# Four scan states per body: two of the four B products formed time-major, B rows by DMA, a paired x projection and a convolution on VectorE alone

**Profiler page.** How to read it: one execution, slowest core, us unless ns; L and a number is a source line. 1 busy time by engine, 2 the same in 40 slices (tenths; PEclk the granted TensorE clock), 3 DMA queues, 4 the chain that set the end, 5 groups by cost and what they waited for, 6 DMA issues and landing times.

```text
span 31543.0 us, 342901 instructions
## 1 busy us (share of the span) xinstructions
PE 24396.3 (77%) x66744; PEld 10981.2 (35%) x67608; DVE 25555.5 (81%) x20448; ACT 17334.0 (55%) x29528; POOL 21708.8 (69%) x11596
## 2 busy tenths in 40 slices
PE   7777777777777777777777777777777777777777
PEld 3333333333333333333333333333333333333333
DVE  8888888887888788888788878887878887888887
ACT  5555555555555555555555555555555555555555
POOL 7766666666766666666676666666667666666666
PEclk8999999999899999999989999999998999999999
DMA  1111111111111111111111111111111111111111
GB/s 52 43 44 44 44 44 44 44 44 41 51 44 44 44 43 44 44 44 44 41 51 44 44 44 44 44 44 44 44 40 52 44 44 44 44 44 44 44 44 41
DMA packets 686810, 1394.18 MB, mean 44 GB/s; under 512 B 77984, under 2 KB 78112, under 8 KB 675488
## 3 DMA queue, kind: packets, MB, share of 16 engines
q1 hardware_dynamic: 685472, 1377.64, 14.0%
HBM read 1364.74 MB, written 12.58 MB: 44 GB/s over the span
## 4 chain that ended last, share of the span: by engine, by line
issue 37%; DVE 23%; POOL 17%; PE 16%; ACT 4%; DVEq 1%; POOLq 1%; ACTq 0%; another core or an unknown queue 0%
DVE hb L839 12%; DVE hb L859 11%; PE ps L380 10%; POOL hb L1057 9%; PE ps L407 2%; POOL work L1000 2%; POOL u_w L991 2%; POOL hb L1024 2%; PE ps L355 2%; ACT y L617 1%; PE ps L373 1%; ACT a_side L661 1%; ACT ps L661 1%; POOL hb L1035 1%; POOL work L1040 1%
## 5 line engine op out<-in xcount | busy, mean ns | idle before, releaser
L1057 POOL TENSOR_TENSOR hb<-hb,crep 128x1536 f32<-128x1536 f32 x4608 | 15874.8, 3448 | 2573.4 <-DVE hb L859 2371.3
L380 PE MATMUL ps<-hb,cst 128*128 128x512 f32 x27648 | 14439.1, 664 | 3381.9 <-POOL hb L1057 1800.2
L661 ACT ACTIVATE ps<-work,a_neg 128x512 f32<-128x512 f32 x10368 | 7101.8, 686 | 4611.1 <-DVE hb L859 4611.1
L380 PEld LDWEIGHTS ps<-hb,cst 128*128 128x128 f32 x27648 | 5506.2, 209 | 9611.5 <-issue 7023.8
L859 DVE TENSOR_TENSOR_SCAN hb<-ps,carry,hb 128x512 f32<-128x512 f32 x5184 | 6270.2, 1265 | 86.4 <-DVE hb L839 21.9
L839 DVE TENSOR_TENSOR hb<-work,ps 128x1536 f32<-128x1536 f32 x3456 | 5973.7, 1728 | 156.2 <-POOL work L1040 156.2
L859 DVE TENSOR_TENSOR_SCAN hb<-ps,hb 128x512 f32<-128x512 f32 x5184 | 5956.5, 1204 | 94.6 <-ACT ps L661 76.0
L1024 POOL TENSOR_TENSOR hb<-xvp,win 128x1024 f32<-128x1024 f32 x216 | 562.0, 2621 | 3879.9 <-ACT xvp L542 3879.9
L859 DVE TENSOR_TENSOR_SCAN hb<-a_side,ps 128x512 f32<-128x512 f32 x1728 | 2063.5, 1213 | 1266.2 <-PE ps L373 1016.4
L859 DVE TENSOR_TENSOR_SCAN hb<-a_side,carry,ps 128x512 f32<-128x512 f32 x1728 | 2129.7, 1266 | 1106.3 <-PE ps L373 963.4
L661 ACT ACTIVATE a_side<-work,a_neg 128x512 f32<-128x512 f32 x3456 | 2345.4, 711 | 822.9 <-DVE hb L859 802.6
(11 more groups left out here) (128 smaller groups left out, 22964.7 us busy)
## 6 DMA issues: line engine op xcount, KB each, us to landing
crep<-c_rows SPq DMA_DIRECT2D x4608, 256.0 KB, 3.1
wout<-w_out SPq DMA_DIRECT2D x36, 1641.0 KB, 7.0
wscan<-w_scan SPq DMA_DIRECT2D x36, 1638.0 KB, 6.7
win<-w_in SPq DMA_DIRECT2D x36, 785.0 KB, 4.6
c_rows<-xd SPq DMA_DIRECT2D x144, 64.0 KB, 1.9
x<-x_in SPq DMA_DIRECT2D x4, 768.0 KB, 5.7
out<-x SPq DMA_DIRECT2D x4, 768.0 KB, 4.3
wscan<-w_tail SPq DMA_DIRECT2D x4, 756.5 KB, 4.0
```

Of the source, the lines that this page charges most:

```text
L380: mm = pe.matmul(ps[:, Y0 + d, :], ident, hb[:, m, d, :], start=start, stop=stop)
L661: nc.scalar.activation(to, delta(kh)[:, s % DT, :], ACT.Exp, scale=a_neg[:, bass.ds(k * N * DT + i * STEPS + s, 1)]).then_inc(exp_done, 1)
L1057: pool.tensor_tensor(hb[:, nn, :, :], hb[:, nn, :, :], spread_c(crep, nn), ALU.mult)\
```

**Timings so far.**

- median of three runs: 31573.47 us (31547.05 to 31612.56)
- profiled execution: its time, its span: 31544.86 us, 31543.0 us
- busy share of the span: VectorE, TensorE, GpSimd, ScalarE: 81%, 77%, 69%, 55%
- chain that ended last, by engine: issue 37%, VectorE 23%, GpSimd 17%, TensorE 16%, ScalarE 4%
- GpSimd's product with C (L1057), x4608: 3448 ns each
- scan step of VectorE (L859), SBUF or PSUM input: 1204 to 1266 ns each
- granted TensorE clock, mean: 0.906

**Computes.**

```python
DI, N, K = 384, 16, 4                       # channels, states, scan directions; L = 32 * 32 = 1024
xv, z = jnp.split(layer_norm(x) @ in_w, 2, axis=-1); z = silu(z)
xc = silu(depthwise_conv3x3(xv) + conv_b)
xs = [x0, x1, reversed x0, reversed x1]     # x0: by rows, x1: by columns, each (b, DI, L)
x_dbl = jnp.einsum('bkdl,kcd->bkcl', xs, xproj_w)          # 12 rows for dt, 16 of B, 16 of C
delta = softplus(jnp.einsum('bkrl,kdr->bkdl', dts, dt_w) + dt_b)
h = exp(d_t[..., None] * A) * h + (d_t * u_t)[..., None] * B_t[:, :, None, :]   # for each t
y_t = einsum('bkdn,bkn->bkd', h, C_t)                      # plus Ds * xs, then the directions are added
x = x + (layer_norm(y) * z) @ out_w
x = x + gelu(layer_norm(x) @ w1 + b1) @ w2 + b2
```

**Patch.** The time-major way is used for two of the four states of a body (states 1 and 3), with two buffers for the scaled copies and three slots for their exponentials; the VectorE product stays for states 0 and 2. The B rows of these come by a broadcast DMA, and ScalarE copies them into the PSUM bank that TensorE filled before; the three bf16 parts of the rows and their splitting are gone. The x projection computes two directions in one matmul (one in partitions 0 to 63, one in 64 to 127), so it has 12 matmuls a layer where there were 24. All nine taps of the convolution are on VectorE, and so are the last steps of the first softplus, which GpSimd did. The unit's first two buffers are doubled. TensorE's order in a body is new, and it adds the skip term y one tile a body in the first three bodies, where it added all three in the last.

```diff
-TURNED = BODY - 1
-PLAIN = BODY - 1
-FREE_T, SLOTS_T = DT, 2
+TURNED, PLAINS = (1, 3), (0, 2)
+PLAIN, TURNS = len(PLAINS), len(TURNED)
+FREE_T, SLOTS_T = TURNS * DT, DT
+FREE_U = 2
 TC = HALF // 128
 B_ROW, C_ROW = 32, 32 + N
-TAPS_V = 7
-CONV_V = TAPS_V + 1
-CONV_P = 1 + 2 * (8 - TAPS_V)
+CONV_V = 9
+KP = K // 2
...
-        xd = sb("xd", [128, K, L])
-        sq = xd
-        parts = sb("parts", [128, K, L], BF16)
+        xd = sb("xd", [128, KP, L])
...
+        sq = hb[:, :, :, :].rearrange("p q d l -> p (q d l)")[:, 0:DT * L].rearrange("p (d l) -> p d l", d=DT)
+        hpad = hb[:, :, :, :].rearrange("p q d l -> p (q d l)")[:, 0:DT * (L + 2)].rearrange("p (d l) -> p d l", d=DT)
...
+        brep = sb("brep", [128, PLAIN, HALF])
         bt = sb("bt", [128, K * NH * TC * N])
-        scaled = sb("scaled", [128, TC, DI])
+        scaled = sb("scaled", [128, TURNS, TC, DI])
         a_side = sb("a_side", [128, SLOTS_T, HALF])
...
-        u_e = sb("u_e", [128, DT, UC])
+        u_es = sb("u_e", [128, 2, DT, UC])
         u_w = sb("u_w", [128, DT, UC])
         u_l = sb("u_l", [128, DT, UC])
-        u_r = sb("u_r", [128, DT, UC])
+        u_rs = sb("u_r", [128, 2, DT, UC])
...
+                        sp.dma_start(rows_bc[k], x_rows(k, B_ROW, 2 * N)).then_inc(bc_stored, 16)
...
+                            def row(n):
+
+                                return rows_bc[k, bass.ds(n, 1), j * HALF:(j + 1) * HALF].to_broadcast([128, HALF])
+
                             for m in range(BODY):
+                                if m in PLAINS:
+                                    p = PLAINS.index(m)
+                                    sp.wait_ge(b_ready, gb * PLAIN + p + 1)
+                                    sp.sem_inc(space_seen, 1)
+                                    sp.dma_start(brep[:, p, :], row(i * BODY + m)).then_inc(b_copied[p], 16)
                                 sp.wait_ge(hc_done, gb * BODY + m + 1)
                                 sp.sem_inc(space_seen, 1)
-                                sp.dma_start(crep[:, m, :], c_rows[k, bass.ds(i * BODY + m, 1), j * HALF:(j + 1) * HALF]
-                                             .to_broadcast([128, HALF])).then_inc(c_copied[m], 16)
+                                sp.dma_start(crep[:, m, :], row(N + i * BODY + m)).then_inc(c_copied[m], 16)
...
-                        for k in range(K):
+                        for q in range(KP):
                             for j in range(NH):
-                                mm = pe.matmul(ps[:, k * NH + j, :], xproj[:, k, t, :], walk(xc[:, t, :], k % 2 == 1, j),
+                                mm = pe.matmul(ps[:, q * NH + j, :], xproj[:, q, t, :], walk(xc[:, t, :], q == 1, j),
...
-                    def row_b(kh, n, gd):
-                        pe.wait_ge(mult_done, gd + 1)
-                        pe.matmul(ps[:, BB, :], sel[:, bass.ds(n, 1), :].rearrange("p a m -> p (a m)"),
-                                  parts[:, stage(kh)[0], stage(kh)[1] * HALF:(stage(kh)[1] + 1) * HALF],
-                                  start=True, stop=True).then_inc(b_ready, 1)
...
-                    def turn_scaled(gb, d):
-
-                        s = TURNED * DT + d
+                    def turn_scaled(gb, t, d):
+
+                        s = TURNED[t] * DT + d
                         pe.wait_ge(scan_done, gb * STEPS + s + 1)
                         for c in range(TC):
                             if d == 0:
-                                pe.wait_ge(scaled_ready, gb * TC + c + 1)
-                            mm = pe.matmul(ps[:, A0 + s % FREE_A, c * 128:(c + 1) * 128], scaled[:, c, d * 128:(d + 1) * 128],
+                                pe.wait_ge(scaled_ready, (gb * TURNS + t) * TC + c + 1)
+                            mm = pe.matmul(ps[:, A0 + s % FREE_A, c * 128:(c + 1) * 128], scaled[:, t, c, d * 128:(d + 1) * 128],
                                            ident, is_transpose=True, start=c == 0, stop=c == TC - 1, skip_group_check=True)
                         mm.then_inc(b_turned, 1)
...
-                        row_b(kh, i * BODY + 1, gb * PLAIN + 1)
                         if follows:
                             accumulate(gb - 1, 2)
-                        row_b(kh, i * BODY + 2, gb * PLAIN + 2)
+                        for d in range(DT):
+                            turn_scaled(gb, 0, d)
                         if follows:
                             accumulate(gb - 1, 3, stop=first)
-                        if last:
-                            _, j, by_columns, _ = stage(kh)
-                            pe.wait_ge(y_ready, it * DT + DT)
-                            pe.wait_ge(y_evac, ONE + it * (KH * DT) + kh * DT)
-                            for d in range(DT):
-                                pe.matmul(ps[:, Y0 + d, :], ident, walk(y[:, d, :], by_columns, j), start=False, stop=False)
-                        if first:
-                            pe.wait_ge(y_evac, ONE + it * (KH * DT) + kh * DT)
-                            if kh == 0:
-                                pe.wait_ge(turn_ready, it * BODIES_L + BODIES)
-                        accumulate(gb, 0, start=first)
-                        if not last:
-                            row_b(kh, (i + 1) * BODY, gb * PLAIN + 3)
-                        elif kh + 1 < KH:
-                            row_b(kh + 1, 0, gb * PLAIN + 3)
-                        turn_scaled(gb, 0)
                         on_kh, on_i = (kh + 2, 0) if last else (kh + 1, i + 1)
                         if on_kh < KH:
                             pe.wait_ge(turn_ready, it * BODIES_L + BODIES + kh * BODIES + i)
                             unit(on_kh, on_i)
-                        turn_scaled(gb, 1)
-                        turn_scaled(gb, 2)
+                        if first:
+                            pe.wait_ge(y_evac, ONE + it * (KH * DT) + kh * DT)
+                        accumulate(gb, 0, start=first)
+                        for d in range(DT):
+                            turn_scaled(gb, 1, d)
                         accumulate(gb, 1)
-
-                    row_b(0, 0, it * BODIES_L * PLAIN)
+                        if not last:
+                            _, j, by_columns, _ = stage(kh)
+                            pe.wait_ge(y_ready, it * DT + DT)
+                            pe.matmul(ps[:, Y0 + i, :], ident, walk(y[:, i, :], by_columns, j), start=False, stop=False)
...
-                    def copy_rows(k):
-
-                        for j in range(NH):
-                            act.wait_ge(xd_summed, it * (K * NH) + k * NH + j + 1)
-                            cols = slice(j * HALF, (j + 1) * HALF)
-                            nc.scalar.activation(xd[:, k, cols], ps[:, k * NH + j, :], ACT.Identity, bias=one_row)
-                            nc.scalar.activation(parts[:, k, cols], ps[:, k * NH + j, :], ACT.Identity, bias=one_row)\
-                                .then_inc(hi_ready, 1)
-
-
-                    copy_rows(0)
-                    copy_rows(1)
+                    def keep_rows(q, j):
+
+                        act.wait_ge(xd_summed, it * (KP * NH) + q * NH + j + 1)
+                        nc.scalar.activation(xd[:, q, j * HALF:(j + 1) * HALF], ps[:, q * NH + j, :], ACT.Identity, bias=one_row)\
+                            .then_inc(rows_ready, 1)
+
+                    keep_rows(0, 0)
+                    keep_rows(0, 1)
                     for d in range(DT):
                         act.wait_ge(v_ready, it * DT + d + 1)
-                        nc.scalar.activation(v_e[:, d, :], ps[:, d % 2, :], ACT.Abs).then_inc(v_abs, 1)
-                        nc.scalar.activation(v_r[:, d, :], ps[:, d % 2, :], ACT.Relu).then_inc(v_relu, 1)
-                        if d + 2 < K:
-                            copy_rows(d + 2)
+                        nc.scalar.activation(v_e[:, d, :], ps[:, V0 + d, :], ACT.Abs).then_inc(v_abs, 1)
+                        nc.scalar.activation(v_r[:, d, :], ps[:, V0 + d, :], ACT.Relu).then_inc(v_relu, 1)
                         act.wait_ge(v_abs, it * DT + d + 1)
                         nc.scalar.activation(v_e[:, d, :], v_e[:, d, :], ACT.Exp, scale=-1.0).then_inc(v_exp, 1)
                         act.wait_ge(v_exp, it * DT + d + 1)
                         nc.scalar.activation(v_w[:, d, :], v_e[:, d, :], ACT.Identity, bias=one_t[:, :]).then_inc(v_w1, 1)
                         nc.scalar.activation(v_l[:, d, :], v_e[:, d, :], ACT.Ln, bias=one_t[:, :]).then_inc(v_ln, 1)
-
-                    def unit_steps(gu):
+                        if d == 0:
+                            keep_rows(1, 0)
+                            keep_rows(1, 1)
...
+                            act.wait_ge(delta_ready, FREE_U + gu - 1)
                             nc.scalar.activation(u_e[:, :, :], raw, ACT.Abs).then_inc(u_abs, 1)
...
+                    def copy_b(p, gb):
+
+                        act.wait_ge(b_copied[p], 16 * (gb + 1))
```

(155 more changed lines are left out.)

121 lines of the change are left out of this document (43 added, 78 removed).

**Predicted.** The scan was taken as bound by VectorE, GpSimd close behind; 61 us from the scan plus 22 us from the prelude make 83 us in each of 36 layers, 2,990 us, so about 28,600 us, range 27,900 to 29,900.

**Effect.** Faster: a run takes 10.1% less time than it did.

The kernel after takes 28396.81 us (median; 28389.55 to 28402.54) against 31561.26 us: a ratio of 0.8995, 95% interval 0.8979 to 0.901, so 3,164 us less. The profiled execution of after has a span of 28393.0 us.

The account below looks back on a forecast made before the run.

Parts of the forecast that it names:

- VectorE sets the pace before: Scan before: bound by VectorE, busy 19.0 us of a 21.0 us body, with GpSimd close behind at 17.9 us.
- GpSimd becomes the longest: Scan after: GpSimd, unchanged at 17.9 us a body, exceeds VectorE's 17.25 us and ScalarE's about 16.9 us.
- A body of 19.3 us: Scan after: a body takes 19.3 us instead of 21.2 us, with some of GpSimd's gaps staying.
- the 61 us that were forecast for the scan: Scan: the shorter body, 19.3 us instead of 21.2 us over 32 bodies, saves 61 us a layer.
- The prelude: Before the scan's first product: some 9 us from the convolution and about 13 us more, 22 us a layer saved.
- The convolution: Prelude: all taps on VectorE end contention with GpSimd; two more taps cost about 2.6 us a tile; some 9 us net.
- The halved x projection, the missing splitting and the shorter softplus: Prelude, before the first product at 979.5 us: these save about 13 us more a layer.
- The way to end slower: Scan: ScalarE delays every step and, with doubled transposes, stretches the body to 22.2 us, about 31,950 us; chance of slower 0.05.

**Why the prediction was right, and where its account had a gap.**

The main cause is that VectorE, the busiest engine of the scan, got one product less in each of 1152 bodies, and that the waits which held it up were shortened at the same time. The kernel went from 31,561 to 28,397 us. With one time-major state instead of two, and all else of the change kept, it took 29,813 us: the second state is worth 1,416 us, 45% of the gain. The rest is, by the second layer's trace, 23.4 us a layer that the scan gains from what changed around the products (some 840 us) and 26.5 us a layer in the prelude (some 950 us).

**VectorE sets the pace before: right.** The prediction took it from the busy times (19.0 us of 21.0 us a body, GpSimd 17.9 us). An extra GpSimd operation of 0.87 us in every body of the kernel before cost nothing (31,544.3 against 31,544.6 us), so GpSimd, though nearly as busy, had that much room. That VectorE set the pace is read from the trace: its instructions fill 607.7 of 678.5 us in the second layer's scan, and most of the rest is its wait for transposes (55.1 us). No run gave VectorE more work in the kernel before; in the new order one product more in each body (52 us of VectorE's time in that layer) lengthens the scan by 36.3 us.

**GpSimd becomes the longest: right, for about two thirds.** The prediction put GpSimd, at 17.9 us a body, above VectorE's 17.25 us. In the kernel after, the same operation costs 0.57 us a body, 660 us in all. In the middle of a half pass GpSimd runs a body in 18.04 us without waiting for another engine, while VectorE's instructions fill 17.3 us a body (552 us for 32 bodies). At the turn from one half pass to the next, TensorE's accumulation waits for ScalarE to empty the sums (15.7 us a layer), and VectorE behind it for transposes. That such waits lift the mean from 18.04 to 19.34 us was read from the traces and not separated by a run.

**A body of 19.3 us: right in size, with a gap in its account.** The forecast credited the product that was taken away and counted the new order only as a risk. It took 1.9 us from a body although the product takes 1.73 us, and the 19.3 us, GpSimd's 17.9 us with 1.4 us of gaps, were put without a sum. The kernel with one time-major state shows that the order, the buffers and the B rows by DMA bring 23.4 us of the scan's 59.7 us a layer by themselves, with VectorE's instructions unchanged: its idle time falls from 70.8 to 50.6 us, and its busy time by 3 us. Two parts were undone alone in that kernel. The skip term's matmuls put back together ahead of the transposes cost 9.2 us a layer (332 us), and the unit's buffers made single again cost 6.7 us (241 us). In the second layer's scan the two cost 11.7 and 6.9 us. If they add up, 5 to 8 us a layer stay with the B rows by DMA, the third slot and the rest of the order, which were not tried one by one.

The second state itself gives less than its 1.73 us a product. VectorE's busy time falls by 52 us in the second layer, but its idle time rises again, from 50.6 to 66.3 us, as GpSimd and the transposes become the next limit; 36.3 us remain. So the 61 us that were forecast for the scan are close to the measured 59.7 us as the sum of one gain that was smaller than thought and one that was not counted, and that the two add up to the forecast is in part luck.

The granted TensorE clock moved as well: over the second layer's scan its mean was 0.91 of full speed (2.4 GHz; the lower level is 1.2 GHz) before, 0.90 with one time-major state and 0.95 after, and an accumulating matmul took 665, 665 and 633 ns. TensorE, forecast to be busy about 1 us a body longer, stayed at 16.5 us (16.4 before). What part the higher clock has in the worth of the second state was not separated.

**The prelude: right, a little small.** The convolution was put at 9 us a layer. Put back as it was, it costs 11.3 us (28,803 us for the kernel). The forecast counted the slow six taps of the first tile, 17.9 us beside GpSimd and 7.9 us without, but not that the first taps of two tiles (2.49 and 2.83 us instead of 0.75 us) and one addition (2.70 us instead of 1.23 us) were drawn out as well. Its 9 us do not follow from its own terms: 10 us of contention, less 2.6 us for two more taps and plus 1.2 us for a saved addition in each of three tiles, make about 6 us. The drawn-out first taps and addition, 5.3 us together, are what was left out. The Trainium skill, "SBUF — State Buffer", section "Who interferes with whom", says that a VectorE instruction with two SBUF inputs contends with a GpSimd instruction that reads SBUF. The six taps and the addition agree.

The halved x projection, the missing splitting and the shorter softplus were put at 13 us and are worth 14.7 us: from the convolution's end to the first product it took 36.7 us before and 22.0 us after. By the timelines 3.8 us of this are the x projection, whose last matmul ended 12.2 us after the convolution before and 8.4 us after it now, and 11 us lie between it and the first product. These were not undone by a run. A part of the 11 us is the same contention, which the forecast did not count: before, GpSimd formed the last softplus steps while VectorE split the rows, and six of the eight VectorE operations between 961.5 and 975.2 us took 10.9 us, where the same operations without GpSimd take 5.2 us (0.69 or 1.22 us each, and 1.64 to 2.18 us beside it). The other two, which began just before a GpSimd operation did, took their usual 1.22 us.

**The way to end slower did not come.** It was ScalarE delaying every step. ScalarE, forecast at 16.9 us a body, is busy 15.9 us now, and VectorE waits for its exponentials only 3.4 us in a layer's scan (2.8 and 0.6 us), where it was 11.9 us before (2.1, 3.6 and 6.2 us). One reason is that its first step of the next unit no longer waits for GpSimd: with single buffers, in the kernel with one time-major state, that wait is back, 42.3 us in 450 us of the scan, and VectorE's waits for exponentials in the time-major steps rise from 0.7 to 15.1 us a layer.

**What to carry to other kernels.**

When the busiest engine is relieved, the next busy time of the list is a floor (here GpSimd's 18.0 us of a body that takes 19.3 us), and the order in which a shared in-order engine serves the others decides a part of what lies above it: look for long work without a deadline, as the skip term here, that stands ahead of short work with one, and spread it. A small dead operation on an engine, put into both kernels, tells whether the engine has room or is on the path: here the same 0.87 us cost 0 us before and 0.57 us a body after. Splitting one elementwise task over VectorE and GpSimd can be slower than VectorE alone when both read SBUF: the convolution took 45.2 us shared and 33.8 us alone.

**What the runs showed of the hardware.**

VectorE's slow-down beside GpSimd depends on where its operands lie. With both tensor inputs in SBUF, six taps took 17.87 us beside GpSimd's taps and 7.89 us without them. The number of inputs is not the whole condition: the first tap of a tile has one tensor input, in SBUF, and took 2.49 and 2.83 us beside GpSimd and 0.75 us without it.

In the scan each product or recurrence has one of its two tensor inputs in PSUM, and no slow-down shows. The first recurrence of the second layer's scan after the change took 1.22 us, while GpSimd was still idle (its first operation of the layer starts at 870.49 us); over that scan, with GpSimd busy for 558 of 619 us, the recurrence takes 1202 ns without and 1262 ns with a start value read from SBUF. The same section of the Trainium skill's page "SBUF — State Buffer" says that an instruction with at most one SBUF input does not contend with GpSimd, outside VectorE's 2-port performance modes. The recurrence agrees (1.22 us without GpSimd, 1.20 us beside it); whether the first tap runs in such a mode no trace shows.

The copy of a B row from SBUF into PSUM, 0.589 us on ScalarE, keeps the product in the form with one SBUF input. A product read straight from SBUF was not tried.
